# Another order of the query tiles in the second layer's causal attention

**Profiler page.** The page is one execution under the profiler, slowest core; times in us unless marked ns, Lnnn a source line. Parts: engine busy times, 40 slices in busy tenths (PEclk is TensorE's granted clock), DMA queues, the critical chain, the costliest instruction groups (busy, mean ns, idle before and its releaser), DMA issues. The chain is left out here.

```text
span 1702.8 us, 30768 instructions
## 1 busy us (share of the span) xinstructions
PE 1592.1 (94%) x10259; PEld 1104.1 (65%) x10260; DVE 938.3 (55%) x1847; ACT 942.3 (55%) x1458; POOL 439.4 (26%) x492
## 2 busy tenths in 40 slices
PE   6989999999999979999899999999579988997998
PEld 5833333333333348888678888888468977996887
DVE  6726656666545557778333333333356645756885
ACT  5679999999999954444122222222243345443332
POOL 0101121121121114655122222222333003002665
PEclk9989999999999989999999999999779998998999
DMA  7893856856723158225711111111402020000001
GB/s 235 211 250 97 191 163 145 200 157 143 167 38 69 24 176 318 77 71 173 249 47 52 49 49 52 47 52 52 140 25 75 1 75 0 2 1 4 26 30 44
DMA packets 88103, 169.40 MB, mean 99 GB/s; under 512 B 13588, under 2 KB 47892, under 8 KB 84852
## 3 DMA queue, kind: packets, MB, share of 16 engines
q1 hardware_dynamic: 80716, 146.83, 30.7%
q0 software_dynamic: 7152, 21.01, 3.8%
q10 hardware_dynamic: 128, 0.13, 0.1%
HBM read 96.67 MB, written 71.26 MB: 99 GB/s over the span
## 5 line engine op out<-in xcount | busy, mean ns | idle before, releaser
L983 PE MATMUL ps_o<-probs,V 128*17 128x512 f32 (+3 forms) x2560 | 293.7, 536 | 2.2 <-POOL probs L854 1.9
L854 POOL TENSOR_SCALAR_AFFINE_SELECT probs<-probs 128x512 f32<-128x512 f32 x128 | 93.7, 745 | 417.3 <-ACT probs L868 417.1
L868 ACT ACTIVATE probs<-ps_third 128x1024 f32<-128x1024 f32 x192 | 199.7, 1040 | 1.1 <-PE ps_third L966 1.1
L868 ACT ACTIVATE probs<-ps_second 128x1024 f32<-128x1024 f32 (+1 forms) x192 | 199.1, 1037 | 1.4 <-PE ps_second L966 0.6
L868 ACT ACTIVATE probs<-ps_first 128x1024 f32<-128x1024 f32 (+1 forms) x192 | 188.8, 983 | 2.0 <-PE ps_first L966 1.5
L1803 DVE COPY slot_hT<-ps_hT 128x512 f32<-128x512 f32 x71 | 49.1, 691 | 196.0 <-PE ps_hT L1845 196.0
L1853 PE MATMUL ps_slot_y<-we_out,slot_hT 128*128 x568 | 136.1, 383 | 1.8 <-issue 1.0
L2373 POOL TENSOR_TENSOR h_lo<-h,h_hi 128x512 fp32r<-128x512 f32 x64 | 89.6, 1420 | 176.3 <-DVE h L2415 176.3
L2252 ACT ACTIVATE probs<-ps_s,neg_row_max 128x512 f32<-128x512 f32 (+2 forms) x80 | 49.4, 624 | 121.1 <-DVE neg_row_max L2200 121.1
L1764 POOL DMA_INDIRECT routed_rows<-slot_y,home_row x71 | 69.4, 978 | 171.7 <-ACT slot_y L1783 166.3
L1853 PEld LDWEIGHTS ps_slot_y<-we_out,slot_hT 128*128 128x128 f32 x568 | 103.3, 192 | 13.9 <-issue 2.5
(11 more groups left out here) (321 smaller groups left out, 4190.9 us busy)
## 6 DMA issues: line engine op xcount, KB each, us to landing
weight_parts<-weight_hi SPq DMA_DIRECT2D x20, 512.0 KB, 4.4
weight_parts<-weight_lo SPq DMA_DIRECT2D x20, 512.0 KB, 5.1
we_hi<-weight_parts SPq DMA_DIRECT2D x19, 512.0 KB, 5.7
we_lo<-weight_parts SPq DMA_DIRECT2D x19, 512.0 KB, 13.6
slot_rows<-slots_in SPq DMA_DIRECT2D x71, 128.5 KB, 2.0
qk_parts<-qk_hi SPq DMA_DIRECT2D x32, 256.0 KB, 4.9
qk_parts<-qk_lo SPq DMA_DIRECT2D x32, 256.0 KB, 5.6
we_hi<-attended_parts SPq DMA_DIRECT2D x16, 512.0 KB, 6.9
```

The costliest lines, as they stand in the source:

```text
L854: pool.affine_select(out=block_of, in_=block_of, compare_op=ALU.is_ge, fill=0.0, base=0, pattern=[[0, HG], [1, P]], channel_multiplier=-1) ...
L868: act.activation(out, score_block(s, parts, off), ACT.Exp).then_inc(exp_ok, 1)
L983: last = pe.matmul(ps_o[32 * h:32 * h + DH + 1, s % 2, off:BT], k["V"][:, group, SEQ_TILES * b + t, h, :], probs[:, at % PROB_BUFS, h, off ...
```

**Timings so far.**

- time, median of 3 runs: 1696.1 us (1695.69 to 1699.72)
- the profiled execution's own time: 1704.87 us
- its span: 1702.8 us, mean granted TensorE clock 0.966
- busy share of the span: TensorE 94%, VectorE 55%, ScalarE 55%, GpSimd 26%
- first score matmul of sequence 0's second-layer attention: at 1262.16 us
- first matmul of sequence 1's keys after it: at 1389.67 us

**Task.**

```python
def _L1_attn_ref(x, W):
    d = x.shape[-1]
    kv = x @ W.T
    K, V = (kv[..., :d], kv[..., d:])
    n = x.shape[-2]
    causal = jnp.tril(jnp.ones((n, n), dtype=bool))
    mask = jnp.where(causal, jnp.float32(0.0), -jnp.inf).astype(x.dtype)
    scores = jnp.einsum('bqd,bkd->bqk', x, K) + mask
    attn = jax.nn.softmax(scores, axis=-1)
    return x + jnp.einsum('bqk,bkd->bqd', attn, V)
...
x = x + _L1_attn_ref(_layernorm(x, axis=-1), L1_attn_W)
x = x + _L1_ffn_ref(_layernorm(x, axis=-1), L1_ffn_W1, L1_ffn_b1, L1_ffn_W2, L1_ffn_b2)
```

**Patch.** The query tiles are taken in twelve turns instead of sixteen. The tiles 5 and 4, 7 and 6, 3 and 2, and 1 and 0 share a turn; the others have one each. The order is 5 4, 7 6, then 15 down to 9, then 3 2, 8 and 1 0. A turn has at most four parts, and part i of a turn lies in PSUM bank i, whichever tile it is of. The scores of the next turn, the transposes and the weighing are now handled by turn; maxima, sums and results still by tile. The work for the next phase moves to turns: the norm's statistics begin at turn 5 (before: tile 9), its square root is at turn 9 (tile 13), its rows are normed at turn 10 (tile 14), and the ternary pieces go two to a turn in turns 1 to 8 (one to each tile). The loads of sequence 1's routed rows are released after turns 0 to 3 (tiles 0, 2, 4, 6).

```diff
-MEASURE_AT, ROOT_AT, APPLY_AT = 9, SEQ_TILES - 3, SEQ_TILES - 2
+TURNS = [(5, 4), (7, 6), (15,), (14,), (13,), (12,), (11,), (10,), (9,), (3, 2), (8,), (1, 0)]
+ROWS = [q for turn in TURNS for q in turn]
+MEASURE_AT, ROOT_AT, APPLY_AT = 5, len(TURNS) - 3, len(TURNS) - 2
+TERNARY_TURNS = range(1, 9)
...
-        PARTS = [(q, g, min(TB, q + 1 - g)) for q in range(SEQ_TILES) for g in range(0, q + 1, TB)]
-        OF = [[n for n, part in enumerate(PARTS) if part[0] == q] for q in range(SEQ_TILES)]
+        PARTS = [(q, g, min(TB, q + 1 - g)) for q in ROWS for g in range(0, q + 1, TB)]
+        OF = [[n for n, part in enumerate(PARTS) if part[0] in turn] for turn in TURNS]
+        ROW_PARTS = [[n for n, part in enumerate(PARTS) if part[0] == q] for q in range(SEQ_TILES)]
+        TURN = [p for p, parts in enumerate(OF) for _ in parts]
...
+        def columns(n, t, count):
+
+            start = (n - OF[TURN[n]][0]) * BT + t * P
+            return slice(start, start + count * P)
...
                 soften(0)
-                for q in range(SEQ_TILES):
-                    for n in OF[q][:2]:
+                for p in range(len(TURNS)):
+                    for n in OF[p][:2]:
                         lows(n)
-                    if q + 1 < SEQ_TILES:
-                        soften(q + 1)
-                    for n in OF[q][2:]:
+                    if p + 1 < len(TURNS):
+                        soften(p + 1)
+                    for n in OF[p][2:]:
                         lows(n)
...
+                    if b and p in TERNARY_TURNS:
+                        ternary(2 * (p - TERNARY_TURNS[0]))
+                        ternary(2 * (p - TERNARY_TURNS[0]) + 1)
+                    for q in TURNS[p]:
+                        result(q)
...
                 score(0)
-                for q in range(SEQ_TILES):
-                    for n in OF[q][:2]:
+                for p in range(len(TURNS)):
+                    for n in OF[p][:2]:
                         turn(n)
-                    if q + 1 < SEQ_TILES:
-                        score(q + 1)
-                    for n in OF[q]:
+                    if p + 1 < len(TURNS):
+                        score(p + 1)
+                    for n in OF[p]:
                         weigh(n)
-                        if n + 2 in OF[q]:
+                        if n + 2 in OF[p]:
                             turn(n + 2)
```

More of the change, by code:

```diff
@@ L2133, in phase_attend @@
         T0 = b * SEQ_TILES
-        PARTS = [(q, g, min(TB, q + 1 - g)) for q in range(SEQ_TILES) for g in range(0, q + 1, TB)]
-        OF = [[n for n, part in enumerate(PARTS) if part[0] == q] for q in range(SEQ_TILES)]
+        PARTS = [(q, g, min(TB, q + 1 - g)) for q in ROWS for g in range(0, q + 1, TB)]
+        OF = [[n for n, part in enumerate(PARTS) if part[0] in turn] for turn in TURNS]
+        ROW_PARTS = [[n for n, part in enumerate(PARTS) if part[0] == q] for q in range(SEQ_TILES)]
+        TURN = [p for p, parts in enumerate(OF) for _ in parts]
+        assert sorted(ROWS) == list(range(SEQ_TILES)) and max(len(parts) for parts in OF) <= SEQ_BLOCKS
+        def columns(n, t, count):
+            start = (n - OF[TURN[n]][0]) * BT + t * P
+            return slice(start, start + count * P)
         with nc.Block() as block:
@@ L2144, in _ @@
                     for i in range(SEQ_BLOCKS):
-                        sp.wait_ge(pv_ok, OF[TB * i // 2][-1] + 1)
+                        sp.wait_ge(pv_ok, OF[i][-1] + 1)
                         for r in range(TOP_K):
@@ L2184, in ternary, with soften @@
                     op.then_inc(cut_ok, 1)
-                def soften(q):
-                    for n in OF[q]:
[L2189 to L2200, removed]
+                def soften(p):
+                    for q in TURNS[p]:
+                        at, parts = ROWS.index(q), ROW_PARTS[q]
+                        for n in parts:
+                            _, g, m = PARTS[n]
+                            dve.wait_ge(s_ok, n + 1)
+                            if n == parts[-1]:
+                                diag = ps_s[:, columns(n, m - 1, 1)]
+                                dve.tensor_tensor(diag, diag, k["causal"][:, :], ALU.add).then_inc(masked_ok, 1)
+                                dve.wait_ge(masked_ok, at + 1)
+                            dve.tensor_reduce(chunk_top[:, q, g // TB:g // TB + 1], ps_s[:, columns(n, 0, m)], AX.X,
+                                              ALU.max).then_inc(chunk_ok, 1)
+                        dve.wait_ge(chunk_ok, parts[-1] + 1)
+                        dve.tensor_reduce(top[:, q:q + 1], chunk_top[:, q, 0:len(parts)], AX.X, ALU.max).then_inc(top_ok, 1)
+                        dve.wait_ge(top_ok, at + 1)
+                        dve.tensor_scalar(neg_top[:, q:q + 1], top[:, q:q + 1], -1.0, None, ALU.mult).then_inc(neg_ok, 1)
                 def lows(n):
@@ L2214, in next_applied, with result @@
                     norm_scale(dve, w, 0, lambda t: k["next_xn"][:, t:t + 1, :], next_row)
+                def result(q):
+                    at, parts = ROWS.index(q), ROW_PARTS[q]
+                    dve.wait_ge(exp_ok, parts[-1] + 1)
+                    dve.tensor_reduce(total[:, q:q + 1], chunk_total[:, q, 0:len(parts)], AX.X, ALU.add
+                                      ).then_inc(total_ok, 1)
+                    dve.wait_ge(total_ok, at + 1)
+                    dve.reciprocal(inv[:, q:q + 1], total[:, q:q + 1]).then_inc(inv_ok, 1)
+                    dve.wait_ge(pv_ok, parts[-1] + 1)
+                    dve.wait_ge(inv_ok, at + 1)
+                    x = k["X"][:, T0 + q, :]
+                    dve.scalar_tensor_tensor(out=x, in0=ps_o[:, at % 2, 0:D], scalar=inv[:, q:q + 1], in1=x,
+                                             op0=ALU.mult, op1=ALU.add).then_inc(used_ok, 1)
@@ L2216, in _ @@
                 soften(0)
-                for q in range(SEQ_TILES):
-                    for n in OF[q][:2]:
+                for p in range(len(TURNS)):
+                    for n in OF[p][:2]:
                         lows(n)
-                    if q + 1 < SEQ_TILES:
-                        soften(q + 1)
-                    for n in OF[q][2:]:
+                    if p + 1 < len(TURNS):
+                        soften(p + 1)
+                    for n in OF[p][2:]:
                         lows(n)
-                    if 0 <= q - MEASURE_AT < AHEAD:
+                    if 0 <= p - MEASURE_AT < AHEAD:
@@ L2225, in _ @@
                         if not b:
-                            dve.wait_ge(summed, TOP_K * (q - MEASURE_AT + 1))
-                        norm_measure(dve, following_norm, q - MEASURE_AT, q - MEASURE_AT, next_row)
-                    if q == APPLY_AT:
+                            dve.wait_ge(summed, TOP_K * (p - MEASURE_AT + 1))
+                        norm_measure(dve, following_norm, p - MEASURE_AT, p - MEASURE_AT, next_row)
+                    if p == APPLY_AT:
                         next_applied()
-                    if b:
-                        ternary(q)
@@ L2233, in _ @@
[L2233 to L2240, removed]
@@ L2241, in _ @@
-                    dve.scalar_tensor_tensor(out=x, in0=ps_o[:, q % 2, 0:D], scalar=inv[:, q:q + 1], in1=x,
-                                             op0=ALU.mult, op1=ALU.add).then_inc(used_ok, 1)
+                    if b and p in TERNARY_TURNS:
+                        ternary(2 * (p - TERNARY_TURNS[0]))
+                        ternary(2 * (p - TERNARY_TURNS[0]) + 1)
+                    for q in TURNS[p]:
+                        result(q)
             @block.scalar
@@ L2247, in weigh @@
                     q, g, m = PARTS[n]
[L2248 to L2252, removed]
+                    p = TURN[n]
+                    if g == 0:
+                        act.wait_ge(neg_ok, ROWS.index(q) + 1)
+                    if n == OF[p][0] and p >= 2:
+                        act.wait_ge(t_ok, OF[p - 2][-1] + 1)
+                    act.activation(probs[:, p % 2, columns(n, 0, m)], ps_s[:, columns(n, 0, m)], ACT.Exp,
                                    bias=neg_top[:, q:q + 1], accum_out=chunk_total[:, q, g // TB:g // TB + 1]
@@ L2261, in high @@
                     act.activation(pT_hi[:, n % 2, 0:m], ps_t[:, n % 2, 0:m], ACT.Copy).then_inc(hi_ok, 1)
-                weigh(0)
-                for q in range(SEQ_TILES):
-                    following = list(OF[q + 1]) if q + 1 < SEQ_TILES else []
-                    for n in OF[q][:2]:
+                for n in OF[0]:
+                    weigh(n)
+                for p in range(len(TURNS)):
+                    following = list(OF[p + 1]) if p + 1 < len(TURNS) else []
+                    for n in OF[p][:2]:
                         high(n)
-                    for at in range(max(len(following), len(OF[q]) - 2)):
+                    for at in range(max(len(following), len(OF[p]) - 2)):
                         if at < len(following):
                             weigh(following[at])
```

(24 more changed lines are left out.)

**Effect.** Change in run time: -0.86%.

The changed kernel takes 1683.74 us (median of 5 runs, 1683.14 to 1686.53) against 1697.4 us before (median of 5, 1695.69 to 1703.71). The ratio is 0.9914, 95% interval 0.9892 to 0.9935: about 14.6 us less by the ratio (the medians lie 13.7 apart), where 6 were forecast.

What follows compares the result with a forecast made beforehand. The prediction took TensorE to bound the second layer's attention. A start gain of 13 us and an end cost of 7 us summed to -6 us, all on the path: 1690 us, range 1683 to 1696.

Steps and rivals of the forecast that it cites:

- What bounds the stages: Second layer's attention: TensorE, nearly gapless at large tiles; at the smallest it waits for softmax chains, granted clock falling to 0.50.
- the start's gain: Opening of both sequences with tiles 5 and 4, then 7 and 6: about 6.5 + 6.5 = 13 us given back.
- The old loss: Ascending start before the change: 9.2 us lost in sequence 0's first 16 us, 10.6 in sequence 1's 22 us.
- the term for what stays: Loss remaining at the new start: some 2.5 us in sequence 0 and 4 us in sequence 1.
- The gap: Between the phases, at each sequence's start: counted within the 2.5 and 4 us of loss that stays.
- The exposed chain: One softmax chain partly exposed at the new opening, counted within the 2.5 and 4 us that stay.
- The end's cost: Last short turns of each sequence: 3 to 4 us more per sequence, 7 us in all.
- The mechanism: At the end, square root, norm rows and results meet short turns; VectorE serves them before low parts; 3 to 4 us per sequence.
- The way to the other side: Short last turns halve TensorE's clock, opening stall drops it too: 10 us lost per end, near 1703 us; slower: 0.08.

**Why the prediction was right in its direction and too small by more than half.**

The main cause of the measured gain is that the small tiles are taken two to a turn. A turn of one small tile gives TensorE less work than the softmax chain of the next tile lasts (its mask, maximum and exponential), so that it waited at each of the six smallest; in a pair, the second tile's work covers the first one's chain in whole or in part, and half the turns remain. With the pairs kept and the order put back to ascending, the two attention stages took 241.1 us together, against 254.3 before and 238.8 with the change, and of 5.3 us of waits for exponentials in sequence 0 2.1 were left. With the order kept and the pairs undone the stages took 252.9, and the kernel 1700.68 us against 1699.91 before in the same runs.

- **What bounds the stages.** The prediction said that TensorE does, that it waits at the small tiles for the softmax chain, and that its clock halves there. This held. The six waits, 5.3 us in sequence 0, vanished with the change. With useless matmuls in these waits of the kernel before, the granted clock stayed at 1.00 in sequence 0 and its stage shrank by 3.3 us (sequence 1's, whose clock was at 0.66 over its first 5 us all the same, by 1.8). That much is the clock's; the larger rest of the start's loss is put down to the waits themselves.
- **The failing step: the start's gain was put at 13 us and measures about 17.7.** By length less busy time times clock, over the first 30 us of each stage, the loss fell from 10.3 to 0.6 us in sequence 0 and from 10.3 to 2.3 in sequence 1. The old loss was read nearly right, as 19.8 us where this sum gives 20.6: the stretches that it was read from took in 1.6 us of the gap ahead of the stages, which isn't part of them, and stopped short of 1.1 us of loss in sequence 0 and about 0.7 in sequence 1. Mis-sized was the term for what stays. The prediction took 2.5 and 4 us off the loss for a partly exposed softmax chain, a stall and the gap ahead of each stage, and 0.6 and 2.3 stayed. The gap was a mistake in the account. It is the same before and after, 1.68 us of TensorE's idle time in sequence 0 and 2.69 in sequence 1, and only 0.19 and 1.41 us of it were inside the stretches whose loss was being summed. The exposed chain was oversized too: in sequence 0 the 4.4 us of scores of tiles 5 and 4 cover it whole, and only a stall of 0.6 us stayed. Sequence 1 kept something that the prediction hadn't named, 1.7 us of low clock after the gap.
- **The end's cost was put at 7 us and measures about 4.3.** Over the last 12 us, TensorE's idle time and low clock cost 4.4 us in sequence 0 (2.1 before) and 3.9 in sequence 1 (1.8 before). The mechanism was the right one for most of it: with the norm's statistics, square root and rows two turns earlier the stages were 3.8 us shorter, and their ends cost 2.6 and 2.3 us. But the waits for low parts at the end are only 1.00 and 1.56 us in sequence 0, where one of 0.98 was before, so 3 to 4 us more per sequence was too much. The other 0.5 us per sequence is the gap ahead of the next phase's first matmul: with two tiles in the last turn, and so two results to make at the end, it is 1.7 us behind sequence 0 and 1.3 behind sequence 1, with one tile there 1.2 and 0.8, whatever the rest of the order.
- **The sum.** 17.7 - 4.3 = 13.4 us, where the stage lengths give 15.5 and the timed runs 14.6. The last 2 us aren't placed; one source, argued and not tried, is that the busy time counts the end of the last matmul ahead of each wait, and the change has fewer waits.
- **The way to the other side** was that the short last turns would halve the clock there. In the change it stayed at 0.93 or above over the last 6 us of both sequences. Behind sequence 0 it did fall: the next phase's first 6 us ran at 0.50, where they had 0.75 before. But that phase, up to sequence 1's first score, took 35.5 us, and 35.7 before, so that it cost the kernel nothing that shows.
- **What the prediction didn't ask** is which half of the change does the work. It reasoned from the large opening tiles, that is mostly from the order, and the order alone gave nothing in the time; that the forecast had the right direction it owes to the pairs that came with it. The order by itself moves the loss from the start to the end: with single tiles TensorE stood idle for 6.9 of sequence 0's last 24 us.

In the kernel before, TensorE's granted clock was 0.50 between waits of 1.58 and 1.18 us for exponentials, and 1.00 in sequence 0 once the waits were filled. The Trainium skill, in "TensorE: Matmul & The Clock Gate", section "HAM oscillation — how this bites in real kernels", tells of a kernel that waits some 3 to 5 us for data ahead of every tile, so that each tile starts at the lower clock. The trace agrees in kind, with shorter waits.

The table load ahead of the square root takes 1.28 us in the trace. The Trainium skill's "ScalarE activation tables: per-element evaluation and per-set limits", section "What a function is on this engine", puts functions of different table sets one load of 1283 ns apart. The trace agrees.

**What to carry to other kernels.**

In a loop where each step's chain on other engines hides behind the neighbour's matrix work, steps that are too small expose it; putting two of them into one step helps at either end of the loop, while changing the order alone here only chose which end pays. Side work that was harmless beside long steps has to move when the steps beside it become short. And when a loss is read from stretches of a trace, take off only what lies inside those stretches.

**What the hardware showed that was not expected.**

TensorE's activity held its clock whether or not it was of use: with the added matmuls the granted clock was 1.00, that is 2.4 GHz, through a start of sequence 0 that had run at 0.60, 0.50 (1.2 GHz) and 0.61, and 3.3 us came back. Sequence 1 starts at 0.66 over its first 5 us in the change and also with the filled waits, although TensorE is busy in all of them; ahead of it lies an idle gap of 2.69 us, and ahead of sequence 0, whose clock stays at 1.00 in both, one of 1.68 us. With the change's order and single tiles, sequence 1 ran its first 5 us at 1.00 and the next 5 at 0.66, so the gap alone doesn't say when the clock is low.
